# Masked attention: both weightings of a pair beside the next scores, rows transposed one pair further ahead

## The diff under test

It acts on the masked phase alone. TensorE: the weighting of graph 0 leaves its own step and is done in the next step directly ahead of that of graph 1 and the scores; the two `mix_heads` follow the scores. ScalarE: both copies of weighted values open the step, and `rows_high` follows them. VectorE: both residuals stand between the two score readings, both statistics, means and normalisations come later in the same step, and `transpose_rows` takes pair i+3 instead of i+2. GpSimd: both `make_rstd` at the end of the step. The last pair's two graphs are closed behind the loop.

```diff
@@ TensorE, step
                     if main:
                         if not is_first(i):
+                            if ph["masked"]:
+                                weigh_values(I - 1, R0 - 2, o, 0)
                             weigh_values(I - 1, R0 - 2, o, 1)
                         scores(I, s, 0, is_first(i))
                     if opening and not (main and ph["masked"]):
                         q_of_high()
                     if main and not is_first(i):
+                        if ph["masked"]:
+                            mix_heads(I - 1, 0)
                         mix_heads(I - 1, 1)
...
                             opening_v(J, o, 0)
                             opening_v(J, o, 1)
                         if main:
-                            weigh_values(I, R0, s, 0, is_first(i))
                             transpose_prob(I, 1, range(R))
-                            mix_heads(I, 0)
@@ TensorE, behind the loop
-                weigh_values(PAIRS * (k + 1) - 1, 2 * (PAIRS * (ph["r"] + 1) - 1), 1, 1)
-                mix_heads(PAIRS * (k + 1) - 1, 1)
+                for g in range(0 if ph["masked"] else 1, 2):
+                    weigh_values(PAIRS * (k + 1) - 1, 2 * (PAIRS * (ph["r"] + 1) - 1), 1, g)
+                for g in range(0 if ph["masked"] else 1, 2):
+                    mix_heads(PAIRS * (k + 1) - 1, g)
@@ ScalarE, step
+                    if closing and ph["masked"]:
+                        copy_att(I - 1, 0)
                     if closing:
                         copy_att(I - 1, 1)
+                    if main and opening and ph["masked"]:
+                        rows_high(*rows_of(ph, i + 2), s)
...
                         copy_probT(I, 0)
-                        if opening and ph["masked"]:
-                            rows_high(*rows_of(ph, i + 2), s)
                         exps(I, 1, (3,))
                         if not ph["masked"]:
                             split_weights(p + 1, split_here(p + 1, i))
-                        copy_att(I, 0)
+                            copy_att(I, 0)
                         copy_probT(I, 1)
@@ VectorE, residual and step
+                        hold(dve, result_ready, 2 * (i - 1 + PAIRS * ph["p"]) + g + 1)   # in residual, masked
...
+                        if ph["masked"]:
+                            transpose_rows(ph, 2, 0)                                      # at the start
                     elif ph["masked"]:
                         for r in range(R):
                             take_scores(I, s, 0, r)
                         if closing:
-                            normalise(ph, i - 1, 0)
+                            residual(i - 1, I - 1, o, 0)
                             residual(i - 1, I - 1, o, 1)
                         for r in range(R):
                             take_scores(I, s, 1, r)
                         if opening:
                             opening_k(J, o, 0)
                             opening_k(J, o, 1)
-                            transpose_rows(*rows_of(ph, i + 2), s)
+                        if i + 3 <= PAIRS:
+                            transpose_rows(*rows_of(ph, i + 3), o)
                         copy_probT_rest(I)
                         if closing:
-                            row_stats(ph, i - 1, 1)
-                            row_mean(ph, i - 1, 1)
+                            for g in range(2):
+                                row_stats(ph, i - 1, g)
+                            for g in range(2):
+                                row_mean(ph, i - 1, g)
...
                         if closing:
-                            normalise(ph, i - 1, 1)
-                        residual(i, I, s, 0)
-                        row_stats(ph, i, 0)
-                        row_mean(ph, i, 0)
+                            for g in range(2):
+                                normalise(ph, i - 1, g)
@@ VectorE, behind the loop
-                normalise(ph, PAIRS - 1, 0)
+                if ph["masked"]:
+                    residual(PAIRS - 1, PAIRS * (k + 1) - 1, 1, 0)
+                    row_stats(ph, PAIRS - 1, 0)
+                    row_mean(ph, PAIRS - 1, 0)
+                else:
+                    normalise(ph, PAIRS - 1, 0)
                 residual(PAIRS - 1, PAIRS * (k + 1) - 1, 1, 1)
                 row_stats(ph, PAIRS - 1, 1)
                 row_mean(ph, PAIRS - 1, 1)
+                if ph["masked"]:
+                    normalise(ph, PAIRS - 1, 0)
                 normalise(ph, PAIRS - 1, 1)
@@ GpSimd, step
                     if not is_last(i):
                         rows_low(*rows_of(ph, i + 2), s)
-                    if main:
+                    if main and not ph["masked"]:
                         make_rstd(ph, i, 0)
+                    if main and ph["masked"] and not is_first(i):
+                        for g in range(2):
+                            make_rstd(ph, i - 1, g)
```

More of the change, by code:

```diff
@@ L850, in attention @@
                 run_pairs(act, step, PAIRS)
+                if ph["masked"]:
+                    copy_att(PAIRS * (k + 1) - 1, 0)
                 copy_att(PAIRS * (k + 1) - 1, 1)
@@ L1482, in step @@
                             scale_prob(i, I, 1)
-                        if not is_first(i):
-                            make_rstd(ph, i - 1, 1)
+                            if not is_first(i):
+                                make_rstd(ph, i - 1, 1)
                     if not is_last(i):
                         rows_low(*rows_of(ph, i + 2), s)
-                    if main:
+                    if main and not ph["masked"]:
                         make_rstd(ph, i, 0)
+                    if main and ph["masked"] and not is_first(i):
+                        for g in range(2):
+                            make_rstd(ph, i - 1, g)
                 step(-1, 1, main=False)
@@ L1534, in convolution @@
                 if before["kind"] == "attention":
-                    make_rstd(before, PAIRS - 1, 1)
+                    for g in range(0 if before["masked"] else 1, 2):
+                        make_rstd(before, PAIRS - 1, g)
                 run_pairs(pool, step)
```

## What the kernel has to compute

```python
def attention(x, adj, Wq, bq, Wk, bk, Wv, bv, beta):        # 12 heads of 32
    q, k, v = heads(x @ Wq + bq), heads(x @ Wk + bk), heads(x @ Wv + bv)
    scores = einsum('bhqd,bhkd->bhqk', q, k) / sqrt(32)
    scores = where(adj > 0, scores + beta * adj, -9e15)
    out = einsum('bhqk,bhkd->bqhd', softmax(scores), v)
    return out                                               # (64, 128, 384)

x = layernorm(x + attention(x, adj, ...))   # block 1, "masked"
x = layernorm(x + gcn_two_layers(x, adj))   # two phases
x = layernorm(x + attention_with_bias_and_output_projection(x, adj))
x = layernorm(x + gcn(x, adj))
```

## The kernel as it stood

| | |
|---|---|
| time, median of 3 runs | 2493.65 us (2492.38 to 2494.34) |
| the profiled execution's own time | 2494.68 us |
| its span | 2492.9 us |
| TensorE (PE) busy | 2447.1 us, 98% |
| VectorE (DVE) busy | 2298.0 us, 92% |
| ScalarE (ACT) busy | 1659.9 us, 67% |
| GpSimd (POOL) busy | 819.7 us, 33% |
| mean granted TensorE clock | 0.995 of full speed |

### Its profile

The page is one execution under the profiler, slowest core; times in us unless marked ns, Lnnn a source line. Parts: engine busy times, 40 slices in busy tenths (PEclk is TensorE's granted clock), DMA queues, the critical chain, the costliest instruction groups (busy, mean ns, idle before and its releaser), DMA issues. The chain is left out here.

```text
span 2492.9 us, 71922 instructions
## 1 busy us (share of the span) xinstructions
PE 2447.1 (98%) x20544; PEld 2298.2 (92%) x20544; DVE 2298.0 (92%) x8796; ACT 1659.9 (67%) x5713; POOL 819.7 (33%) x1515
## 2 busy tenths in 40 slices
PE   8999999999999999999999999999999999999998
PEld 7999999989999999999999999999999989999998
DVE  6999888888998888999999989999999989999998
ACT  6888888884444444556565578877788775555555
POOL 1212212211111111333333345555555543333333
PEclk9999999999999999999999999999999999999999
DMA  6233233324323222543443433222332224434432
GB/s 147 69 85 81 72 81 85 77 70 111 69 64 74 68 65 68 142 105 88 103 103 91 103 101 77 68 64 64 76 72 64 64 65 96 102 90 102 102 91 79
DMA packets 636299, 211.72 MB, mean 85 GB/s; under 512 B 513008, under 2 KB 636144, under 8 KB 636144
## 3 DMA queue, kind: packets, MB, share of 16 engines
q1 hardware_dynamic: 636144, 210.19, 34.9%
HBM read 147.20 MB, written 62.91 MB: 84 GB/s over the span
## 5 line engine op out<-in xcount | busy, mean ns | idle before, releaser
L771 ACT ACTIVATE prob<-score,neg_max 128x128 f32<-128x128 f32 x1536 | 596.1, 394 | 105.3 <-DVE neg_max L1057 105.3
L622 PE MATMUL bank<-w_hi,xT_hi 128*128 128x384 f32 x1728 | 598.2, 346 | 0.0
L622 PE MATMUL bank<-w_hi,xT_lo 128*128 128x384 f32 x1728 | 581.8, 337 | 0.0
L622 PE MATMUL bank<-w_lo,xT_hi 128*128 128x384 f32 x1728 | 581.7, 337 | 0.0
L622 PEld LDWEIGHTS bank<-w_lo,xT_hi 128*128 128x128 f32 x1728 | 325.7, 188 | 0.0
L622 PEld LDWEIGHTS bank<-w_hi,xT_hi 128*128 128x128 f32 x1728 | 325.3, 188 | 0.0
L622 PEld LDWEIGHTS bank<-w_hi,xT_lo 128*128 128x128 f32 x1728 | 324.9, 188 | 0.0
L771 ACT ACTIVATION_READ_ACCUMULATOR prob<-score,neg_max 128x1 f32 x1536 | 295.2, 192 | 0.0
L874 ACT ACTIVATE side_hi<-score 128x384 fp32r<-128x384 f32 x192 | 101.0, 526 | 210.9 <-DVE score L1334 210.9
L430 PE MATMUL bank<-xT_hi,w_hi 128*128 128x256 f32 x1152 | 212.5, 293 | 11.5 <-ACT w_hi L692 9.1
L492 PE MATMUL bank<-ident,prob 128*128 128x128 f32 x1536 | 202.3, 278 | 4.9 <-POOL prob L1472 3.0
(11 more groups left out here) (125 smaller groups left out, 6382.8 us busy)
## 6 DMA issues: line engine op xcount, KB each, us to landing
between<-y_out SPq DMA_DIRECT2D x256, 192.0 KB, 1.9
x_in<-between SPq DMA_DIRECT2D x512, 96.0 KB, 3.1
x_res<-between SPq DMA_DIRECT2D x96, 384.0 KB, 3.4
adj_in<-in_adj SPq DMA_DIRECT2D x160, 128.0 KB, 3.1
x_in<-in_x SPq DMA_DIRECT2D x128, 96.0 KB, 3.3
x_res<-in_x SPq DMA_DIRECT2D x32, 384.0 KB, 3.4
out_dram<-y_out SPq DMA_DIRECT2D x64, 192.0 KB, 1.9
w_raw<-in_L_gnn_Wk SPq DMA_DIRECT2D x2, 576.0 KB, 5.9
```

Source lines behind the costliest of these rows:

```text
L622: last = nc.tensor.matmul(dst, xT[a][:, c, g * N:(g + 1) * N], w[b][:, weight, c, :], start=x == 0, stop=x == len(steps) - 1)
L771: last = nc.scalar.activation(prob[g][:, r, m, :], score[g][:, r, m, :], ACT.Exp, bias=neg_max[g][:, hd:hd + 1], scale=-1.0, accum_out=p_s ...
```

## A guess before measuring

TensorE was taken to bound the masked attention, with VectorE near its limit in preparing pairs. Saving 0.3 us in each of 31 pairs (9.3 us), less some 2 us at the end, gave 2486 us, range 2480 to 2494.

## On the chip

Faster: a run takes 0.64% less time than it did.

The changed kernel takes 2477.29 us (median of 6 runs, 2475.43 to 2479.07) against 2493.99 us of the kernel before beside it (2491.59 to 2495.8). The ratio is 0.9936, 95% interval 0.9926 to 0.9947: faster by 16.0 us, interval 13.2 to 18.5.

The account below looks back on a forecast made before the run.

Parts of the forecast that it names:

- TensorE's saving of 0.3 us a pair: Masked attention, TensorE: joining the lone weighting to the other saves 0.10 on entry, 0.14 at transposes, up to 0.1 joined.
- ScalarE's row form moves off the path: Masked attention, ScalarE: the row form moves into a 1.27 us wait for the first scores, off the path.
- the transposes have more slack than the rest: Steady stage: no new wait expected, the transposes having more slack than the other work; no size given.
- The preparing pairs: Twelve pairs where VectorE also prepares the next weights and is nearly full: the same 0.3 us saved in each.
- The danger on VectorE: Preparing pairs: both residuals between score readings delay second scores and key copies 0.6 us each; 2501 us; slower over 0.2%: 0.12.
- The forecast's 0.4 us for the shift of the second reading: Steady stage, VectorE: second score reading comes some 0.4 us later, about half covered by added mixing on TensorE.
- The later pairs: Masked pairs after the preparing ones: the same 0.3 us saved in each, no new wait expected.
- The end of the phase: Last pair: both graphs close behind the loop, exposing some 2 us of weighting and VectorE work, a loss.

## Looking back

### Why the forecast was right in its direction and half in its size

**The main cause.** Two moves together give the gain, and the larger part needs both. Joining the two weightings spares TensorE 0.27 to 0.34 us in each pair, because the run of small-tile matmuls (32 rows or columns) is entered and left once less. This only counts because ScalarE's row form, the rounding of a later pair's rows (0.84 us), leaves its place ahead of the last exponentials in the same change. With the weightings joined and the row forms left where they were the kernel took 2491.72 us against 2492.18, no gain; with the change as it is but a useless ScalarE copy of 0.84 us in the old place it took 2492.73 against 2491.86, again no gain. With the row forms moved alone it took 2487.77 against 2492.18. So the whole change gives 16.0 us, and its two halves by themselves give 0 and about 4.

**TensorE's saving of 0.3 us a pair: right.** The forecast added 0.10 us on entry to the lone weighting, 0.14 on the transposes behind it and some 0.1 for the joined run. The best pair fell from 16.64 us to 16.33 and 16.40 in turn, 0.27 on the mean. With the weightings put apart again and nothing else changed, a pair took 16.70 us instead of 16.37, and the kernel 2486.28 us against 2492.18, a ratio of 0.9979 where the whole change has 0.9936. The Trainium skill, TensorEngine Tiling (Array Packing), section Key Properties, says that a change of tiling mode drains TensorE. The traces fit that with 0.34 us for one more excursion into the small tiles, though they show the price only and not a drain.

**"ScalarE's row form moves off the path": the step that failed.** I read the 1.27 us that ScalarE idled for the first scores as proof that the move was free, and put it into the sum at nothing. I also wrote that the transposes have more slack than the rest. I didn't ask what the row form held up in its old place. The lone weighting had stood for 0.8 us between the value projection and the second transposes; once it is gone the transposes come that much earlier and ask for exponentials that aren't ready. With the row forms left in their place the twelve transposes took 1.62 and 1.78 us instead of 1.22, which is more than the 0.30 us saved (0.26 of the 1.78 are a gap that I can't explain, but the useless copy brings it back too). So the 0.3 us came out only because the two moves were made together, which was luck: the forecast didn't have the condition in it.

**The preparing pairs: mis-sized.** These are pairs 1 to 12, in which VectorE also prepares the next phase's weights. I gave them the same 0.3 us and held VectorE's fullness for a danger. They fell from 16.94 to 16.37 us, 0.58 each, 6.35 us in 11 pairs. In the kernel before, VectorE set their length: it waited for nothing (0.3 us in nine pairs), its step was 17.00 us, and in all six pairs from 101 to 203 us TensorE waited ahead of its second scores until VectorE had read the first. 1.2 us of VectorE's step were its weight remainder (one subtraction on the next phase's weights) held up beside GpSimd's row remainder: 1.83 us against 0.61. Moving the row forms puts GpSimd's work beside VectorE's reading of PSUM. With the row forms moved alone TensorE's wait is gone and these pairs take 16.66 us, TensorE's own length with the weightings apart. That the freed VectorE time, and not ScalarE's earlier row form, let them fall is read from these waits and isn't isolated: putting a GpSimd operation back made the weight remainder 1.35 us only, and the pairs stayed at 16.69.

**The danger on VectorE: it didn't come.** The forecast's way to 2501 us had both residuals, between the two score readings, make the second scores late. TensorE's second scores wait for the first reading, and both residuals now stand behind that one. With one more GpSimd operation a pair, VectorE was busy 49.52 of 50 us from 100 to 150 us in the changed order, and the pairs there still took 16.37 us. The forecast's 0.4 us for the shift of the second reading is too small besides: the normalisation that leaves the place between the readings took 0.48 us, and the one of 0.72 stands elsewhere, so it is 1.12 - 0.48 = 0.64 us. The waits of the kernel after from 30 to 500 us show TensorE waiting for no VectorE operation.

**The later pairs: a little more than forecast.** They fell from 16.76 to 16.37 us, 0.39 each, 7.35 us in 19 pairs. The part beyond 0.3 are irregular pairs of 16.9 to 17.2 us in the kernel before that are gone. In the kernel before TensorE waited now and then, ahead of its second scores, for VectorE's reading of the first; between the two it now has two head transposes instead of one, which gives VectorE more time. That this cures it is my reading: the kernel with the row forms moved alone still had such pairs (17.25, 16.97 us), the changed kernel (16.41 at most) and the one with the weightings apart again (16.76 at most) had none, but no run changes only this.

**The end of the phase: wrong in sign.** I charged 2 us for closing two graphs behind the loop. From the last value projection to the first projection of the next phase it was 562.73 - 538.24 = 24.5 us before and 546.36 - 523.46 = 22.9 after, a gain of 1.6. The order of the closing work goes with it: the stretch took 24.5 to 25.2 us in the three kernels that weigh graph 0 in its own step, and 21.6 to 23.7 in the five that don't. In the last pair of the kernel before, TensorE waited 2.46 us at the lone weighting with the second transposes queued behind it:

```profile
556.43 1.46 PE L510 MATMUL bank<-prob,v 128*32 128x128 f32 x24 [2.46 <-ACT prob L779]
557.81 2.55 PE L492 MATMUL bank<-ident,prob 128*128 128x128 f32 x12
...
562.43 0.55 PE L520 MATMUL bank<-ident,attT 128*128 128x128 f32 x3 [0.61 <-ACT attT L787]
562.73 0.42 PE L622 MATMUL bank<-w_hi,xT_hi 128*128 128x384 f32 x1
```

In the kernel after, the transposes go ahead of both weightings and the next phase starts right behind them:

```profile
540.39 2.79 PE L492 MATMUL bank<-ident,prob 128*128 128x128 f32 x12 [1.21 <-ACT prob L783]
543.12 2.32 PE L510 MATMUL bank<-prob,v 128*32 128x128 f32 x48
545.37 1.24 PE L520 MATMUL bank<-ident,attT 128*128 128x128 f32 x6
546.36 0.43 PE L626 MATMUL bank<-w_hi,xT_hi 128*128 128x384 f32 x1
```

**The sum.** 6.35 + 7.35 + 1.59 us, and 1.08 by which the second value projection started earlier, make the 16.37 us between the two traces up to the second phase. The forecast had about 9.3 - 2 = 7.3 us. Over these 30 pairs it missed 3.6 us at the end of the phase, 3.05 in the preparing pairs, 1.65 in the later ones, and the 1.08 at the start. That last part I don't attribute: the second value projection started between 32.1 and 35.2 us in seven of the eight kernels and at 37.6 in the changed kernel with one more GpSimd operation, with no order in it that I could read.

### What to carry to other kernels

Before a block is taken out of a full engine's order, ask what the next block on it waits for: the removed block was also time in which that wait was hidden, and whatever stands ahead of the awaited work on its own engine must go with it. Judge the halves of such a change together, since each alone may show nothing. And read an operation's mean by form: one that takes three times what its shape takes elsewhere may be held by a neighbour on another engine. Here it was, and moving the neighbour brought it back to 0.61 us.

### What the runs showed of the hardware that I had not expected

A GpSimd operation from SBUF to SBUF held up three of VectorE's operations, with their operands in SBUF, until it had ended, even on unrelated tiles. A mask sum went from 0.48 to 1.59 us beside a GpSimd operation of 1.36 us, a weight remainder from 0.61 to 1.85 beside one of 1.83, and two normalisations together from 0.86 to 2.31 beside one of 1.83. It isn't so for every operation: VectorE operations that read PSUM kept their lengths, and so did a small reciprocal in SBUF (0.23 us) that ran beside the row remainder at 308.51 us in the kernel before. The Trainium skill, SBUF — State Buffer, section Who interferes with whom, states it as an exclusive lock on a port pair that VectorE and GpSimd share, where the one that starts second waits for the whole of the other. The traces agree: VectorE's operation started second, and the mask sum and the weight remainder ended 0.28 and 0.41 us behind GpSimd's. In a profile this shows as VectorE's busy time, not as a wait.
